# A fused transformer layer on one core: LoRA products and the first row maxima inside the last projections, the maxima turned by VectorE, and the first product with V of each pair of heads in halves

## The chip, the core and the metric

The kernel runs on one core of one Trainium2 chip. The metric is the device time of one execution in microseconds (us), lower is better. Engines are called by the names of the profile: PE is TensorE (matmuls and transposes), PEld its weight loads, DVE VectorE, ACT ScalarE, POOL GpSimd, SP SyncE, which here only issues DMAs.

## What is computed

One pre-norm transformer layer on 2 sequences of 1024 rows and 512 columns: attention with 32 query heads and 8 key/value heads of 16 columns, then a gated feed-forward part whose three weights each carry a LoRA term of rank 16. Everything is float32.

```python
def attn(x, w_q, w_k, w_v, w_o):              # x: 2 x 1024 x 512, 32 heads of 16, 8 KV heads
    q, k, v = x @ w_q, x @ w_k, x @ w_v       # cut into heads; k and v repeated 4 times
    scores = einsum('bhqd,bhkd->bhqk', q, k) / sqrt(16)
    weights = softmax(scores, axis=-1)
    return heads_joined(einsum('bhqk,bhkd->bhqd', weights, v)) @ w_o

def lora(x, w, a, b):                         # rank 16
    return x @ w.T + (x @ a.T) @ b.T

x = x + attn(layernorm(x), w_q, w_k, w_v, w_o)
z = layernorm(x)
hidden = silu(lora(z, gate_w, gate_a, gate_b)) * lora(z, up_w, up_a, up_b)    # 1376 columns
x = x + lora(hidden, down_w, down_a, down_b)
```

## The kernel before

The order of the work on each engine is written out by hand; engines meet at semaphores alone, and each engine takes its instructions in order, so an instruction that waits holds up all that stand behind it on its engine.

**Projections.** The 2048 rows are cut into 4 chunks of 512. `project(c)` computes 6 groups of 128 columns for a chunk (m = 0 to 3 for q, 4 for k, 5 for v). Each group is 12 matmuls of 512 columns into one PSUM bank (4 slices of the 512 input columns, and for each high by high, low by high and high by low parts; `product`, lines 1110 to 1112). ACT copies the high part of the result out (`qp`), DVE subtracts it for the low part (line 952), and SP stores both to DRAM and loads them again as rows of `qaug` and `kaug`, one tile for each pair of heads.

**LoRA.** The 35 products of the LoRA factors (`lora_product`, line 1177), which are later added to the feed-forward weights, go into banks 6 and 7 in turn; ACT copies each out to `w_sum` (line 750) before its bank is used again. 20 of them stand inside the last chunk's projections. The other 15 stand in a stretch of their own behind them, here called the tail, with 3 of the places below and the turning of the last chunk's v (`turn_v`).

**Attention.** It runs over 32 pairs of heads, and for each pair over 8 tiles of 128 keys, in 256 steps; 32 steps (4 pairs) are one turn of the loop, and r counts steps in it. A step (`step` of PE) issues four score matmuls (line 1247, 128 keys by 512 queries, for 2 heads and 2 halves of the queries), and ACT takes the exponential of each out of 3 banks in rotation (line 817). The products with V of the step before (8 matmuls' worth into bank 7, accumulated over the 8 tiles of keys) stand among them: `pv_half` (line 1272) puts one half of the columns behind the second and the other behind the fourth score matmul. For the first tile of a pair `pv` (line 1260) issues all at the end of the step, since the bank must first be emptied by ACT's `keep_o` (line 825, `o_raw`).

**Maxima.** Softmax subtracts each query's maximum over 1024 keys, computed ahead, 12 steps before its use. A unit of it is one tile of 128 queries of one head: two matmuls of 512 keys (`max_unit`, line 1140) into one of two slots of 2 banks, and one DVE reduction over the 1024 results (line 929) into a column of `negmax`. A step holds two units, one for each slot; a slot is written again when its reduction is done (`s_mred`). A pair has 16 units. When they are done (steps with r % 8 == 4), PE turns `negmax` (`turn_max`, line 1155) into a bank of the scores, ACT copies it to `mturned` (`keep_turned`, line 738), POOL splits it into high and low rows (lines 639 and 641), and SP places them with four small DMAs into rows 48 and 49 of each head's part of `qaug` (line 453), where the score matmul adds them in. The first 12 steps' worth of units (24 units, 12 *places*) has no attention to go beside: 3 places stand in chunk 2, 6 in chunk 3 and 3 in the tail.

In the last 12 steps there are no units and the output projection begins; behind them comes the feed-forward part.

Of the kernel before, what the change touches and what calls it, by code (L numbers as in the profile page):

```python
# [12 lines left out]
P = 128  # L13
# [26 lines left out]
MEAN_BEHIND = 4  # L40
LEAD = 12
# [4 lines left out]
T_STEP = 4  # L46
# [11 lines left out]
LAST_VT_BANK = 5  # L58
PIECE = WCOLS // PAIRS
LORA_A_COLS = 2 * D + HT * P  # L60
# [36 lines left out]
def build(nc, x, w_q, w_k, w_v, w_o, w_ffn, lora_a, lora_b, qs, ks, os_, rs, x2s, out):  # L97
    ctx = ExitStack()
    with ctx:
# [69 lines left out]
        mturned = at("mturned", [MAXUNITS, P], F32)  # L169
        ones = at("ones", [MAXUNITS, P], F32)  # L170
# [11 lines left out]
        negmax = [at(f"negmax{i}", [P, P], F32) for i in range(2)]  # L182
# [68 lines left out]
        s_mrows = sem("max_turned_kept")  # L251
# [73 lines left out]
        TAIL = 3  # L325
        PLACES = [(2, m) for m in range(3, 6)] + [(3, m) for m in range(6)] + [(CHUNKS, k) for k in range(TAIL)]
        BESIDE = {at: r for r, at in enumerate(PLACES, -LEAD)}
        LORA_TILES = len(lora_tiles)
        LORA_IN_TAIL = 5

        def lora_group(c, m, part):

            if c == CHUNKS - 1 and m > 0:
                return range(4 * m - 4 + 2 * part, 4 * m - 2 + 2 * part)
            if c == CHUNKS and part == 1:
                return range(20 + LORA_IN_TAIL * m, min(LORA_TILES, 20 + LORA_IN_TAIL * (m + 1)))
            return range(0)
# [4 lines left out]
        def vt_bank(c):  # L342
            return VT_BANK if c < CHUNKS - 1 else LAST_VT_BANK

# [9 lines left out]

        def turn_bank(r):

            return bank[4] if r < 0 else bank[score_bank(r + 1, 1)]
# [13 lines left out]
        def _(sp):  # L371
# [47 lines left out]
            for c in range(CHUNKS):  # L419
# [6 lines left out]
                for m in range(5):  # L426
# [34 lines left out]
            sp.wait_ge(s_ones1, 1)  # L461
            load_k(0, 1)
            place_max(0, 0)
            for r in range(2, 4):
                load_q(0, r)
            sp.wait_ge(s_qst[0], 16 * 3 * CHUNKS)
            sp.wait_ge(s_qst[1], 16 * 2 * CHUNKS)
            load_piece(0, 0)
# [113 lines left out]
        def _(pool):  # L582
# [45 lines left out]
            pool.memset(ones[:, :], 1.0).then_inc(s_ones1, 1)  # L628
            pool.memset(root[:, :], -0.5).then_inc(s_ones1, 1)
            pool.wait_ge(s_ones1, 4)  # L630

            def split_max(i, r):
# [8 lines left out]
                pool.tensor_tensor(mrows[par][1][:, :], mturned[:, :], mrows[par][0][:, :], ALU.subtract)\  # L641
# [85 lines left out]
        def _(a):  # L727
# [4 lines left out]
            def keep_turned(i, r):  # L732

                pair = r // KT + 1
                if not isinstance(i, int) or 4 * i + pair > 0:
                    a.wait_ge(s_split, 4 * i + pair)
                a.wait_ge(s_mturn, 4 * i + pair + 1)
                a.activation(mturned[:, :], turn_bank(r)[0:MAXUNITS, 0:P], ACT.Copy).then_inc(s_mrows, 1)  # L738

# [13 lines left out]
            def keep_v(c):  # L753
# [5 lines left out]
                             bank[vt_bank(c)].rearrange("p (t k d) -> p k t d", t=CT, k=KV_HEADS), ACT.Copy)\  # L759
# [20 lines left out]
            for c in range(CHUNKS):  # L780
                for m in range(5):
                    n = 5 * c + m
                    keep_lora(c, m, 0)
                    a.wait_ge(s_proj, 6 * c + m + 1)
# [12 lines left out]
                    keep_lora(c, m, 1)  # L797
                keep_lora(c, 5, 0)
                a.wait_ge(s_proj, 6 * c + 6)
                if c:  # L800
                    a.wait_ge(s_vback, c)
                a.activation(vt[:, :], bank[PROJ_BANKS[5]], ACT.Copy).then_inc(s_vt, 1)
                if BESIDE.get((c, 5)) == T_STEP - KT:
                    keep_turned(0, T_STEP - KT)
# [4 lines left out]
            for k in range(TAIL):  # L809
                keep_lora(CHUNKS, k, 1)  # L810
# [623 lines left out]
```

## Time and profile before

| | |
|---|---|
| median of 3 runs | 1217.3 us (1216.39 to 1220.19) |
| the profiled execution | 1216.91 us, of which the span of the trace is 1215.0 us |
| PE busy | 1185.9 us (98%) |
| DVE busy | 791.4 us (65%) |
| ACT busy | 695.1 us (57%) |
| POOL busy | 209.2 us (17%) |
| the chain of work that ended last | PE 90%, ACT 5%, DVE 2%, DMA 2% |

Busy time is the sum of an engine's instructions with overlaps counted once. The ends of matmuls are modelled, so a PE that is busy is not a PE at its peak: what it achieves is read from the distance between the starts of its matmuls. Times in rows are counted from the start of the span.

### The profile page before, as it was taken

How to read it: one execution, taken by the hardware profiler on the slowest of the kernel's cores; microseconds unless marked ns; L12 is line 12 of the kernel's file. 1: busy time of each engine (PE TensorE's matmuls, PEld its weight loads, DVE VectorE, ACT ScalarE, POOL GpSimd, SP SyncE). 2: the span in 40 equal slices, each digit the busy share in tenths (PEclk: the TensorE clock that was granted, in tenths of full speed). 3: DMA queues.
4: the chain of work that ended last, by engine and by line, in shares of the span. 5: the costliest groups of instructions: out<-in, count | busy, mean ns of one | idle time of the engine just before them, and what ended most of it. 6: DMA issues, size and time to landing. Idle time of an engine off the chain costs nothing.

```text
span 1215.0 us, 19933 instructions
## 1 busy us (share of the span) xinstructions
PE 1185.9 (98%) x8067; PEld 655.4 (54%) x8067; DVE 791.4 (65%) x822; ACT 695.1 (57%) x1295; POOL 209.2 (17%) x229
## 2 busy tenths in 40 slices
PE   5998999999999999999999999989999999999998
PEld 4775333333333333333333333458878887887886
DVE  6665899999999999999999999231242133123112
ACT  3335888888888888888888888452112112201111
POOL 4250212121212112121212122003002000200000
PEclk9997899999999999999999999999999999999999
DMA  7743112121212112121212122131004004001000
GB/s 235 220 152 106 35 46 76 34 77 45 60 51 65 57 47 64 55 68 38 72 46 75 35 63 77 58 127 58 1 39 170 1 35 154 21 18 57 30 1 35
DMA packets 44635, 82.06 MB, mean 68 GB/s; under 512 B 10624, under 2 KB 12672, under 8 KB 43904
## 3 DMA queue, kind: packets, MB, share of 16 engines
q1 hardware_dynamic: 44544, 80.79, 21.2%
q8 instruction: 64, 1.05, 0.4%
q14 instruction: 27, 0.22, 0.1%
HBM read 52.71 MB, written 27.53 MB: 66 GB/s over the span
## 4 chain that ended last, share of the span: by engine, by line
PE 90%; ACT 5%; DVE 2%; DMA 2%; issue 1%; SPq 0%; DVEq 0%; ACTq 0%
PE psum L1247 26%; PE psum L1272 18%; PE psum L1110 13%; PE psum L1112 13%; PE psum L1111 13%; PE psum L1260 4%; ACT probs L817 3%; ACT o_raw L825 1%; PE psum L1140 1%; PE psum L1177 1%; DMA q_parts<-qp 1%; PE psum L1155 1%; DMA w_raw<-w_q 1%; PE psum L1332 1%; DVE stats L893 0%
## 5 line engine op out<-in xcount | busy, mean ns | idle before, releaser
L929 DVE TENSOR_REDUCE negmax<-psum 128x1 f32<-128x1024 f32 x512 | 622.6, 1224 | 48.3 <-PE psum L1140 42.5
L817 ACT ACTIVATE probs<-psum 128x512 f32<-128x512 f32 x1024 | 555.3, 600 | 102.8 <-PE psum L1247 53.4
L1247 PE MATMUL psum<-qaug,kaug 50*128 50x512 f32 x1024 | 384.6, 450 | 7.4 <-ACT probs L817 1.8
L1140 PE MATMUL psum<-kaug,qaug 48*128 48x512 f32 x1024 | 384.6, 455 | 1.2 <-DVE negmax L929 1.2
L1247 PEld LDWEIGHTS psum<-qaug,kaug 50*128 50x128 f32 x1024 | 157.2, 185 | 241.9 <-ACT probs L817 205.9
L1272 PE MATMUL psum<-probs,v_cur 128*32 128x256 f32 x3392 | 271.2, 391 | 0.0
L863 ACT ACTIVATE act<-psum 128x512 f32<-128x512 f32 (+1 forms) x44 | 26.3, 597 | 285.9 <-PE psum L1112 285.9
L1049 DVE TENSOR_TENSOR act<-psum,act 128x512 f32<-128x512 f32 (+1 forms) x44 | 30.4, 692 | 240.4 <-ACT act L863 240.4
L1140 PEld LDWEIGHTS psum<-kaug,qaug 48*128 48x128 f32 x1024 | 153.8, 186 | 13.4 <-DVE negmax L929 9.7
L1272 PEld LDWEIGHTS psum<-probs,v_cur 128*32 128x32 f32 x3392 | 66.8, 108 | 150.0 <-issue 97.7
L1110 PE MATMUL psum<-z2h,w_hi 128*128 128x512 f32 (+1 forms) x352 | 138.9, 395 | 1.7 <-DVE z2l L1076 1.7
L1112 PE MATMUL psum<-z2l,w_hi 128*128 128x512 f32 (+1 forms) x352 | 138.8, 394 | 0.0
L1111 PE MATMUL psum<-z2h,w_lo 128*128 128x512 f32 (+1 forms) x352 | 138.1, 392 | 0.0
L639 POOL TENSOR_TENSOR mrows<-mturned,ones 16x128 fp32r<-16x128 f32 x32 | 14.7, 459 | 358.8 <-ACT mturned L738 358.8
L1110 PEld LDWEIGHTS psum<-z2h,w_hi 128*128 128x128 f32 (+1 forms) x352 | 65.2, 185 | 18.4 <-issue 2.6
L1111 PEld LDWEIGHTS psum<-z2h,w_lo 128*128 128x128 f32 (+1 forms) x352 | 65.4, 186 | 16.6
L1112 PEld LDWEIGHTS psum<-z2l,w_hi 128*128 128x128 f32 (+1 forms) x352 | 65.2, 185 | 16.5
L656 POOL TENSOR_TENSOR w_sum<-w_sum,stage 128x520 f32<-128x520 f32 x32 | 41.5, 1297 | 171.4 <-DMA stage<-w_ffn 171.4
L1110 PE MATMUL psum<-w_hi,hh 128*128 128x512 f32 (+1 forms) x176 | 69.9, 397 | 0.0
L1112 PE MATMUL psum<-w_lo,hh 128*128 128x512 f32 (+1 forms) x176 | 69.3, 394 | 0.0
L1111 PE MATMUL psum<-w_hi,hl 128*128 128x512 f32 (+1 forms) x176 | 69.2, 393 | 0.0
L1055 DVE TENSOR_TENSOR hl<-act,hh 128x512 fp32r<-128x512 f32 (+1 forms) x44 | 30.7, 698 | 30.2 <-ACT hh L866 30.2
(97 smaller groups left out, 903.4 us busy)
## 6 DMA issues: line engine op xcount, KB each, us to landing
qaug<-q_parts SPq DMA_DIRECT2D x192, 64.0 KB, 2.2
stage<-w_ffn SPq DMA_DIRECT2D x32, 260.0 KB, 2.8
q_parts<-qp SPq DMA_DIRECT2D x16, 512.0 KB, 3.3
o_sums<-o_raw SPq DMA_DIRECT2D x32, 256.0 KB, 2.0
kaug<-k_parts SPq DMA_DIRECT2D x96, 64.0 KB, 2.2
xin<-x SPq DMA_DIRECT2D x16, 256.0 KB, 3.7
o_in<-o_sums SPq DMA_DIRECT2D x16, 256.0 KB
den<-inverted_sums SPq DMA_DIRECT2D x16, 256.0 KB
```

The source lines that it names most:

```text
L656: pool.tensor_tensor(w_sum[:, cols], w_sum[:, cols], stage[par][:, :], ALU.add)\
L817: a.activation(probs[(r % 2) * 4 + s][:, :], bank[score_bank(r, s)], ACT.Exp, scale=SCALE)\
L929: v.tensor_reduce(negmax[pair % 2][:, col:col + 1], maxslot[q], AX_X, ALU.max, negate=True).then_inc(s_mred, 1)
L1049: v.tensor_tensor(act[h % 2][0:rows, :], slot(i, 1)[0:rows, :], act[h % 2][0:rows, :], ALU.mult).then_inc(s_free, 1)
L1055: v.tensor_tensor(hl[h % 2][0:rows, :], act[h % 2][0:rows, :], hh[h % 2][0:rows, :], ALU.subtract).then_inc(s_hl, 1)
L1110: pe.matmul(dst, lh, rh, start=first and t == 0, stop=False)
L1111: pe.matmul(dst, ll, rh, start=False, stop=False)
L1112: ins = pe.matmul(dst, lh, rl, start=False, stop=last and t == n - 1)
L1140: ins = pe.matmul(maxslot[q][:, half * 512:(half + 1) * 512], qaug[pair % 4][rows, qt * P:(qt + 1) * P], kaug[pair // 2 % 2][rows, half * ...
L1247: pe.matmul(bank[score_bank(r, s)], kaug[pair // 2 % 2][rows, kt * P:(kt + 1) * P], qaug[pair % 4][rows, half * CHUNK:(half + 1) * CHUNK], ...
L1260: ins = pe.matmul(bank[PVBANK][32 * s:32 * s + 32, :], v_cur[pair // 2 % 2][:, kt, :], probs[(r % 2) * 4 + s][:, :], start=kt == 0, stop=k ...
L1272: ins = pe.matmul(bank[PVBANK][32 * s:32 * s + 32, cols], v_cur[pair // 2 % 2][:, kt, :], probs[(r % 2) * 4 + s][:, cols], start=False, st ...
```

## The change

1. The 15 LoRA products and 3 places of the tail move into chunk 3's projections, and the tail is gone. Inside a group, `product` is now called for one slice at a time, with `lora_product` behind the first and third slice and behind the group, and places behind the second slice (part 0) and behind the group (part 1). Chunk 3 has 9 places in place of 6.
2. The last chunk's v is turned within the first step of attention, behind its first score matmul; ACT's copy of it (`keep_v`) stands behind its first exponential. It is kept in `z` on the way, since its old tile lies in `w_sum`.
3. `negmax` is 32 columns wide, and DVE turns it in four squares of 32 by 32 straight into `mturned`, behind the first reduction of the next pair. PE's transpose, ACT's copy and three waits of PE on them are gone; POOL's first instruction of the split is a copy, no product with ones.
4. The first product of a pair goes in halves too where there are units beside it: behind the third and the fourth score matmul of its step (`first_half = 2`).
5. SP loads the second `kaug` and the third and fourth `qaug` during chunk 3, behind the stores of its groups 0, 1 and 2, no longer behind the placing of the first maxima.

```diff
+TURN_UNIT = 0
-        TAIL = 3
-        PLACES = [(2, m) for m in range(3, 6)] + [(3, m) for m in range(6)] + [(CHUNKS, k) for k in range(TAIL)]
+        PLACES = [(2, 3, 1), (2, 4, 1), (2, 5, 1), (3, 0, 1), (3, 1, 0), (3, 1, 1), (3, 2, 1), (3, 3, 0), (3, 3, 1),
+                  (3, 4, 1), (3, 5, 0), (3, 5, 1)]
-        LORA_IN_TAIL = 5
+        LORA_COUNTS = [((3, m, part), 1 if (m, part) == (0, 2) else 2) for m in range(6) for part in range(3)]
+        V_BESIDE = {2: LORA_FIRST[3, 0, 2], 3: LORA_TILES}
...
+                    if c == CHUNKS - 1 and m == 0:
+                        sp.wait_ge(s_ones1, 1)
+                        load_k(0, 1)
+                    if c == CHUNKS - 1 and m in (1, 2):
+                        load_q(0, m + 1)
...
-                pool.wait_ge(s_mrows, n + 1)
-                pool.tensor_tensor(mrows[par][0][:, :], mturned[:, :], ones[:, :], ALU.mult).then_inc(s_mhi, 1)
+                pool.wait_ge(s_mturn, SQUARES * (n + 1))
+                pool.tensor_copy(mrows[par][0][:, :], mturned[0:MAXUNITS, :]).then_inc(s_mhi, 1)
...
-            keep_v(CHUNKS - 1)
-            for k in range(TAIL):
-                keep_lora(CHUNKS, k, 1)
...
-                if r % KT == T_STEP and not (isinstance(i, int) and i == TURNS - 1 and r > TURN - KT):
-                    keep_turned(i, r)
+                    if i == 0 and r == 0 and s == 0:
+                        keep_v(CHUNKS - 1)
...
+            def turn_max(n):
+
+                v.wait_ge(s_mred, MAXUNITS * (n + 1))
+                if n:
+                    v.wait_ge(s_split, n)
+                for g in range(SQUARES):
+                    square = slice(SQUARE * g, SQUARE * (g + 1))
+                    v.transpose(mturned[:, square], negmax[n % 2][square, :]).then_inc(s_mturn, 1)
...
                     v.tensor_reduce(negmax[pair % 2][:, col:col + 1], maxslot[q], AX_X, ALU.max,
                                     negate=True).then_inc(s_mred, 1)
+                    if unit == TURN_UNIT and 4 * i + pair > 0:
+                        turn_max(4 * i + pair - 1)
...
-            def turn_max(i, r):
-
-                pair = r // KT + 1
-                pe.wait_ge(s_mred, TURN_UNITS * i + MAXUNITS * (pair + 1))
-                if r >= 0:
-                    pe.wait_ge(s_exp, 4 * (TURN * i + r) + 3)
-                else:
-                    pe.wait_ge(s_res, 5 * CHUNKS)
-                pe.transpose(turn_bank(r)[:, 0:P], negmax[pair % 2][:, :], ident[:, :]).then_inc(s_mturn, 1)
...
-                        product(bank[PROJ_BANKS[m]], weights[:2], rows[:2], True, False)
+                        dst = bank[PROJ_BANKS[m]]
+                        product(dst, weights[0:1], rows[0:1], True, False)
                         lora_product(c, m, 0)
-                        product(bank[PROJ_BANKS[m]], weights[2:], rows[2:], False, True).then_inc(s_proj, 1)
+                        product(dst, weights[1:2], rows[1:2], False, False)
+                        if (c, m, 0) in BESIDE:
+                            max_units(BESIDE[c, m, 0])
+                        product(dst, weights[2:3], rows[2:3], False, False)
+                        lora_product(c, m, 1)
+                        product(dst, weights[3:4], rows[3:4], False, True).then_inc(s_proj, 1)
...
-                if s == 1 and kt == (T_STEP + 1) % KT and not (isinstance(i, int) and i == TURNS - 1 and r > TURN - KT):
-                    pe.wait_ge(s_mrows, 4 * i + (r - 1) // KT + 2)
...
-                halves = with_pv and units > 0 and (r - 1) % KT > 0
+                halves = with_pv and units > 0
+                first_half = 2 if (r - 1) % KT == 0 else 1
                 for s in range(4):
                     score(i, r, s)
                     if units:
                         max_unit(i, r, s // 2, s % 2)
                     if s < len(pieces):
                         project_first(pieces[s])
-                    if halves and s % 2:
-                        pv_half(i, r - 1, s // 2)
+                    if i == 0 and r == 0 and s == 0:
+                        turn_v(CHUNKS - 1)
+                    if halves and s == first_half:
+                        pv_half(i, r - 1, 0)
+                    if halves and s == 3:
+                        pv_half(i, r - 1, 1)
```

What this does to the order of PE at the end of the projections, before: L1140 with x4 is a place, L1155 turns the maxima of the first pair, L1177 are LoRA products, L1186 turns v, and L1247 is the first score of attention.

```order
L1112 MATMUL psum<-zl_59,wp_hi 128x512
L1140 MATMUL psum<-kaug_82,qaug_81 128x512 x4
L1155 MATMUL psum<-ident,negmax_105 128x128
L1177 MATMUL psum<-lb,la 128x512 x2
L1140 MATMUL psum<-kaug_82,qaug_81 128x512 x4
L1186 MATMUL psum<-ident,vt 128x128 x4
...
L1140 MATMUL psum<-kaug_82,qaug_81 128x512 x4
L1177 MATMUL psum<-lb,la 128x512 x5
L1140 MATMUL psum<-kaug_82,qaug_81 128x512 x4
L1177 MATMUL psum<-lb,la 128x512 x5
L1247 MATMUL psum<-qaug_80,kaug_82 128x512
```

The same place of the changed kernel, the second half of the last group and the first step (L1108 to L1110 are the projections there, L1138 places and units, L1163 LoRA products, L1174 turns v, L1233 are scores).

```order
L1138 MATMUL psum<-kaug_82,qaug_81 128x512 x4
L1108 MATMUL psum<-zh_58,wp_hi 128x512
L1109 MATMUL psum<-zh_58,wp_lo 128x512
L1110 MATMUL psum<-zl_59,wp_hi 128x512
L1163 MATMUL psum<-lb,la 128x512 x2
...
L1138 MATMUL psum<-kaug_82,qaug_81 128x512 x4
L1163 MATMUL psum<-lb,la 128x512 x2
L1233 MATMUL psum<-qaug_80,kaug_82 128x512
L1138 MATMUL psum<-kaug_82,qaug_81 128x512
L1174 MATMUL psum<-ident,z 128x128 x4
```

Two LoRA products stand between the last place and the first score, where a stretch of its own stood; the last two places are 6 projection matmuls and 2 LoRA products apart.

On DVE, the reductions (L929) of two pairs in attention before, with what each waits for in brackets.

```order
L929 TENSOR_REDUCE negmax_105<-psum 128x1 [waits max_scores,max_turned]
L929 TENSOR_REDUCE negmax_105<-psum 128x1 [waits max_scores] x15
L929 TENSOR_REDUCE negmax_106<-psum 128x1 [waits max_scores,max_turned]
L929 TENSOR_REDUCE negmax_106<-psum 128x1 [waits max_scores] x15
```

The same of the changed kernel (L922 are reductions, L914 the turning in squares).

```order
L922 TENSOR_REDUCE negmax_104<-psum 128x1 [waits max_scores]
L914 STREAM_TRANSPOSE mturned<-negmax_105 32x32 [waits max_rows_split,max_reduced]
L914 STREAM_TRANSPOSE mturned<-negmax_105 32x32 x3
L922 TENSOR_REDUCE negmax_104<-psum 128x1 [waits max_scores] x15
```

Behind the first reduction of each pair stand four transposes now, which wait for the last reduction of the pair before and for POOL's split of the maxima before those.

## Rows read from the trace of the kernel before

**Rows 1.** Page: the TensorE clock granted in 40 slices of the span
```profile
PEclk9997899999999999999999999999999999999999
```
**Rows 2.** Windows: start:end, its length, busy PE, PEld, DVE, ACT, POOL, clock, DMA
```profile
77.20:103.10 25.90, 25.90 (x120) 18.57 (x118) 17.13 (x17) 13.03 (x26) 1.64 (x5) 1.00 0.36 121
103.10:120.50 17.40, 13.72 (x36) 6.01 (x35) 9.43 (x8) 10.02 (x20) 0.97 (x3) 0.65 0.26 70
120.50:130.40 9.90, 9.87 (x48) 4.13 (x48) 6.36 (x6) 6.02 (x12) 3.30 (x4) 0.57 0.10 29
130.40:778.00 647.60, 642.67 (x5671) 239.78 (x5667) 601.14 (x506) 554.27 (x1048) 128.33 (x170) 1.00 0.20 58
```
**Rows 3.** Timeline of PE, chunk 3, a place: start, us, line, [idle before <-releaser]
```profile
84.13 0.39 PE L1111 MATMUL psum<-zh,wp_lo 128*128 128x512 f32 x1
84.36 0.39 PE L1112 MATMUL psum<-zl,wp_hi 128*128 128x512 f32 x1
84.67 0.73 PE L1140 MATMUL psum<-kaug,qaug 48*128 48x512 f32 x4
85.33 0.66 PE L1177 MATMUL psum<-lb,la 128*128 128x352 f32 x2
85.83 0.40 PE L1110 MATMUL psum<-zh,wp_hi 128*128 128x512 f32 x1
```
**Rows 4.** Timeline of PE, the tail and the first score
```profile
107.99 1.98 PE L1177 MATMUL psum<-lb,la 128*128 128x512 f32 x3 [0.65 <-ACT w_sum L750]
...
120.53 0.76 PE L1247 MATMUL psum<-qaug,kaug 50*128 50x512 f32 x1 [0.89 <-ACT w_sum L750]
```
**Rows 5.** Timeline of DVE, chunk 3, one group
```profile
94.28 0.69 DVE L952 TENSOR_TENSOR qp<-psum,qp 128x512 fp32r<-128x512 f32 x1 [1.51 <-ACT qp L790]
94.89 2.35 DVE L929 TENSOR_REDUCE negmax<-psum 128x1 f32<-128x1024 f32 x2
```
**Rows 6.** Timeline of PE, half a step inside a pair
```profile
192.48 0.49 PE L1140 MATMUL psum<-kaug,qaug 48*128 48x512 f32 x1
...
192.82 0.39 PE L1140 MATMUL psum<-kaug,qaug 48*128 48x512 f32 x1
193.14 0.64 PE L1272 MATMUL psum<-probs,v_cur 128*32 128x256 f32 x8
...
193.71 0.49 PE L1140 MATMUL psum<-kaug,qaug 48*128 48x512 f32 x1
```
**Rows 7.** Timeline of PE, the step with a pair's first product
```profile
187.17 0.49 PE L1247 MATMUL psum<-qaug,kaug 50*128 50x512 f32 x1
...
188.02 0.50 PE L1140 MATMUL psum<-kaug,qaug 48*128 48x512 f32 x1
...
189.02 1.06 PE L1260 MATMUL psum<-probs,v_cur 128*32 128x512 f32 x8
190.01 0.50 PE L1247 MATMUL psum<-qaug,kaug 50*128 50x512 f32 x1
```
**Rows 8.** Timeline of PE, around the turning of the maxima
```profile
196.17 0.49 PE L1247 MATMUL psum<-qaug,kaug 50*128 50x512 f32 x1
...
199.24 0.49 PE L1247 MATMUL psum<-qaug,kaug 50*128 50x512 f32 x1
```
**Rows 9.** Timeline of DVE, between the two places above
```profile
190.82 7.38 DVE L929 TENSOR_REDUCE negmax<-psum 128x1 f32<-128x1024 f32 x6 [0.43 <-PE psum L1140]
```
**Rows 10.** Timeline of DVE, chunk 1: four short instructions in a row
```profile
38.08 0.38 DVE L905 BATCH_NORM_AGGREGATE mv<-stats 128x2 f32<-128x6 f32 x4
```
**Rows 11.** Groups by line and shape, DVE: busy us, mean ns of one
```profile
L975 DVE RECIPROCAL sums<-sums 128x64 f32<-128x64 f32 x8 | 4.4, 544 | 3.4 <-DMA sums<-o_sums 3.4
L897 DVE RECIPROCAL rstd<-std 128x4 f32<-128x4 f32 x4 | 0.7, 178 | 1.5 <-ACT std L730 1.5
```
**Rows 12.** Timeline of ACT, the same step as rows 7
```profile
187.44 0.60 ACT L825 ACTIVATE o_raw<-psum 128x512 f32<-128x512 f32 x1
```
**Rows 13.** Instructions writing qaug, 195 to 206 us: min/median/max ns, first and last start
```profile
L453 SPq DMA_DIRECT2D qaug<-mrows x4: 635/638/641, 199.2 to 201.3; - x4
```

More of the change, by code:

```diff
@@ L45 @@
 T_BEHIND = 30
-T_STEP = 4
 PARTS = 4
@@ L181, in build @@
         cursor[0] = max(cursor[0], RP + 4 * (LORA_A_COLS + LORA_B_COLS))
-        negmax = [at(f"negmax{i}", [P, P], F32) for i in range(2)]
+        negmax = [at(f"negmax{i}", [P, SQUARE], F32) for i in range(2)]
         region(RP)
@@ L919, in low_rows @@
                         .then_inc(s_zl, 1)
+            def turn_max(n):
[5 more added lines that the diff above has]
+                    v.transpose(mturned[:, square], negmax[n % 2][square, :]).then_inc(s_mturn, 1)
             def max_step(i, r, units):
-                for q in units if isinstance(units, range) else range(units):
+                for q in range(units):
                     pair, unit = unit_of(r, q) // MAXUNITS, unit_of(r, q) % MAXUNITS
-                    if unit == 0 and (pair >= 2 or not isinstance(i, int) or i > 0):
-                        v.wait_ge(s_mturn, 4 * i + pair - 1)
                     v.wait_ge(s_max, TURN_UNITS * i + unit_of(r, q) + 1)
@@ L961, in _ @@
                         norm(c + 2)
-                    if (c, m) in BESIDE:
-                        max_step(0, BESIDE[c, m], range(1, 2))
-                if (c, 5) in BESIDE:
-                    max_step(0, BESIDE[c, 5], 2)
-            for k in range(TAIL):
-                max_step(0, BESIDE[CHUNKS, k], 2)
+                    beside(c, m, 1)
+                beside(c, 5, 0)
+                beside(c, 5, 1)
             def units_in(i, r):
@@ L1272, in pv_half @@
                     ins = pe.matmul(bank[PVBANK][32 * s:32 * s + 32, cols], v_cur[pair // 2 % 2][:, kt, :],
-                                    probs[(r % 2) * 4 + s][:, cols], start=False,
+                                    probs[(r % 2) * 4 + s][:, cols], start=kt == 0 and part == 0,
                                     stop=kt == KT - 1 and part == 1, skip_group_check=True)
@@ L1291, in project_first, with step @@
                     ins.then_inc(s_full, 1)
-            def step(i, r, with_pv=True, units=2, turned=True, pieces=()):
-                halves = with_pv and units > 0 and (r - 1) % KT > 0
+            def step(i, r, with_pv=True, units=2, pieces=()):
+                halves = with_pv and units > 0
+                first_half = 2 if (r - 1) % KT == 0 else 1
                 for s in range(4):
@@ L1359, in _ @@
                 first = O_PIECES * (r - O_STEP)
-                step(TURNS - 1, r, units=2 if r < TURN - LEAD else 0, turned=r < TURN - KT,
+                step(TURNS - 1, r, units=2 if r < TURN - LEAD else 0,
                      pieces=range(max(0, first), min(CT * DT, first + O_PIECES)))
```

94 lines of the change are left out of this document (40 added, 54 removed).

## The prediction

> **What bounds the kernel now.** I read the page first. PE is busy 98% of the span and makes 90% of the chain, so a gain must come out of the distances between PE's matmuls. The clock line shows two slices below 9, the fourth and fifth [rows 1]. The windows say what lies there: the tail, 103.1 to 120.5, at a mean granted clock of 0.65, and the first three steps of attention, to 130.4, at 0.57; before and after it is 1.00 [rows 2]. At 0.5 the engine is at 1.2 GHz, at 1.00 at 2.4. The last projections just before have no idle time (25.90 of 25.90), the tail has 3.7 us of it (17.40 less 13.72), where PE waits for ACT's copies of LoRA results and for reductions [rows 2, 4].
>
> Then attention at full clock, 647.6 us. Inside a pair the half step repeats every 1.23 us: 192.48 to 193.71 from one unit's matmul to the next [rows 6], and six reductions on DVE take 7.38, also 1.23 each [rows 9]. Which sets the pace? In chunk 3, where both units are ready, two reductions take 2.35 together [rows 5], so the second starts about 1.13 after the first. DVE could go at 1.13 and is kept at 1.23 by PE. DVE starts some 0.07 after PE's last matmul of the unit (192.82 + 0.39 = 193.21; the reduction starts at 190.82 + 2 x 1.23 = 193.28) [rows 6, 9]. PE is the bound, with little to spare on DVE.
>
> A pair would be 16 half steps, 19.68 us. Two places cost more. The step with a pair's first product runs from 187.17 to 190.01, 2.84 for 2.46: 0.38 lost [rows 7]. Around the turning of the maxima, two half steps and the transpose take 196.17 to 199.24, 3.07 for 2.46: 0.61 lost [rows 8]. Together 0.99 a pair; this is what the change can win there.
>
> **Part 1, the tail into chunk 3.** From the last projection matmul's start (84.36) over a place to the LoRA product (85.33) is 0.97, of which 0.23 is the matmul (84.13 to 84.36): a place costs 0.74. Two LoRA products cost 0.50 (85.33 to 85.83), 0.25 each [rows 3]. The moved work is 3 x 0.74 + 15 x 0.25 = 6.0 us at full clock. Without new waits chunk 3 ends at 103.1 + 6.0 = 109.1, where the first score stood at 120.53 [rows 4].
>
> There are new waits. A place fills both slots, and DVE needs 2.35 for them, plus 0.07 to start and about as much to report: 2.5. The next place inside the same or the next group comes after 6 projection matmuls and 2 LoRA products, 1.4 + 0.5, plus the 0.1 in which its first slot's matmul goes ahead: 2.0. Seven places (or the first step) follow so closely, and twice to four times the subtraction of the low parts, 0.6 on DVE [rows 5], stands between too. I take 0.5 to 0.6 each, 3.8 together: the first score at 112.9. ACT has 35 copies and the rest in these 36 us and is not the limit; the new chunk-3 products come in twos, with at least 3 matmuls between.
>
> The first score also needs the first pair's maxima. DVE turns them in group 3, and SP places them behind the store of group 4. Four issues of 0.64 [rows 13] and a landing are some 5 us; group 5 and its places take over 6. Priced at nothing, with a cover of about 1 us. SP's 18 loads of `qaug` and `kaug` stand now between the stores of chunk 3; the groups are 5 us apart and six loads take under 3.
>
> The first three steps took 9.9 at the low clock [rows 2]. At full clock they are 3 x 2.46 = 7.4, and I add 0.8, since the turning of v waits for the last LoRA copies and the first units for slots: 8.2. Step 3 begins at 121.1, where it began at 130.4: **a gain of 9.3**. Bounds: no new wait at all, 14; the clock low in these steps as before and 5 us of waits, 6.
>
> **Part 2, the transposes on DVE.** PE loses the transpose and its waits: 0.61 for 30 pairs, and perhaps 0.3 for the last, where no units stand. DVE gets four transposes of 32 by 32 a pair. The trace has none. Nearest rows: four aggregates of 2 to 6 columns occupy 0.38 from first start to last end [rows 10], that is under 0.07 from one to the next once they run; a short instruction alone takes 0.18 [rows 11]. With 32 columns at the reduction's 1.1 ns, 0.035, one transpose is 0.10 (as the row) to 0.18 (alone). I take 0.10, since the four stand in a row like the aggregates: 0.40, plus 0.03 for the wait.
>
> What does 0.43 of lateness do? A reduction ends at 193.28 + 1.22 = 194.50; PE writes that slot again at 192.48 + 2.46 = 194.94 [rows 6, 9]. Less 0.05 to report, PE does not notice the first 0.39. So 0.04 is lost, and the rest of the lateness melts by nearly 0.1 a reduction. With 0.18 each, 0.36 is lost. With 0.07 each, nothing.
>
> The rule that speaks against this is in the Trainium skill, VectorE: DVE Perf Modes, section on the TRN2 errata: the latency of SBUF is exposed between instructions, so many small tiles pay it each, with a measured fixed part of about 150 cycles. By it four transposes would take 0.76, an estimate from that page, the pair would lose 0.4, and the sum would be 1198 us in place of 1187. The aggregates in a row do not agree with it.
>
> One instruction stands badly: in six turns the reciprocal of the sums, 0.54 [rows 11], follows the same step's second reduction, so DVE is late by 0.4 and then 0.45 more. Before, the lost 0.61 hid it. Now 0.42 is lost, 6 times: 2.5.
>
> POOL and SP get the maxima sooner: DVE's transposes begin when the first reduction of the new pair ends, near 197.0, PE's began at 197.4 and ACT's copy stood behind it. The last placing DMA was issued at 201.3 [rows 13], and the pair's first score came five half steps after 199.24, at 205.4. No new wait.
>
> Sum of part 2: 30 x (0.61 - 0.04) + 0.3 - 2.5 = **14.9**.
>
> **Part 3, the first product in halves.** In the step of rows 7 the third unit matmul waits for its slot until 188.02. Then as inside a pair [rows 6]: a half product after 0.32 (192.82 to 193.14), at 188.34, for 0.57 (193.14 to 193.71), the fourth score at 188.91, the second half 0.34 later, the next step at 189.82. That is 0.19 less than 190.01. The bank must be emptied first: ACT's copy ends at 188.04 [rows 12], 0.3 before it is wanted. Gain 30 x 0.19 = **5.7**; bounds: nothing, or the whole 0.38, 11.
>
> **The sum.** 9.3 + 14.9 + 5.7 = 29.9. The profiled execution took 1216.9 (span 1215.0 and 1.9 around it), so 1187.0; the median of the runs is 0.4 above it: 1187.4.
>
> **Rivals.**
>
> *The transposes cost their full 0.18 each.* Then 0.36 is lost a pair and part 2 is 30 x 0.25 + 0.3 - 2.5 = 5.3; in all 20.3, 1197. For it speaks that each has a semaphore update and another start partition; against it the row of aggregates, which update one too.
>
> *The clock falls in the start again.* The tail had idle pieces of 0.65 and less (3.7 us in 17.4) and fell to the low clock with them; the new chunk 3 has 3.8 us in 36, the densest of it at its end. Then the steps cost 9.9 again and part 1 is about 6: 1191.
>
> *The halves bring nothing,* since they cost PE 2 x 0.57 and the whole 1.00 (189.02 to 190.01), and the copy out of the bank may come late: 1193.
>
> *Slower.* The squares could be slow on DVE like the reciprocal, whose 64 columns take 0.54, and not like an aggregate. Then four are 2.2, a pair loses 1.8, and all else gives 9.3 + 5.7 + 0.3 - 2.5 = 12.8 beside 30 x (0.61 - 1.8) = -36: slower by 23, 1240. The point from which it decides: 30 x (0.61 - loss) = -12.8, a loss of 1.04, a transpose of 0.35. Only the reciprocal speaks for it.
>
> **How the numbers follow.** The forecast has a chance of 0.47, the full price 0.24, the low clock 0.11, the halves without gain 0.08, the slow squares 0.05; 0.05 is left for a better case, with aggregates' price and half the waits, 1181. The likeliest gives 1187.4. The range of 1181 to 1201 leaves out the slow squares and a mixture of full price and low clock. A measurement of this kernel can tell about 0.3%, 3.7 us, from no change: faster by more 0.92, within it 0.03, slower 0.05.
>
> **What would show it.** Right: no stretch between the last projection and the first score, the first score near 113; clock 9 in all slices behind the start; reductions of a pair 1.23 apart but for one gap of about 1.6 with four transposes in it; pairs (ACT's copy of `o`) 19.9 apart, where they are 20.7; no wait of PE for a maximum over 0.1 but in six steps. Wrong: transposes over 0.15 apart, waits of the units' matmuls for reductions in each pair; or a first score beyond 116. The largest term is part 2, so the price of a transpose makes the prediction wrong first.

## The result, and the profile after

| | before | after |
|---|---|---|
| median | 1217.65 us (20 executions, 1213.8 to 1228.93) | 1208.34 us (20 executions, 1203.12 to 1220.91) |
| ratio of the times | | 0.9912, 95% interval 0.9888 to 0.9937 |
| the profiled execution | 1216.91 us | 1213.13 us |

The change makes the kernel faster by 0.9%. I had forecast 1187.4 us, 2.5%, with a range of 1181 to 1201: the direction was right, the size was not, and the time lies outside the range. Each execution of the same kernel shows its own granted clock for TensorE, and that explains most of the width: in the 20 executions of after the mean over the span goes from 1.00 (1203 to 1205 us) to 0.983 (1218 to 1221 us). Before was never at 1.00 over its span: its 58 executions beside the experiments stand between 0.971 and 0.996.

The page of after, first the busy time of the engines, then the clock in 40 slices, the engines' shares of the chain, and DVE's reductions:

```profile
PE 1190.9 (98%) x8283; PEld 660.3 (55%) x8283; DVE 804.6 (66%) x950; ACT 687.9 (57%) x1263; POOL 203.9 (17%) x228
...
PEclk9999699999999999999999999999999999999999
...
PE 95%; DVE 2%; DMA 1%; ACT 1%; issue 0%; SPq 0%; DVEq 0%; ACTq 0%
...
L922 DVE TENSOR_REDUCE negmax<-psum 128x1 f32<-128x1024 f32 x512 | 613.3, 1217 | 28.7 <-PE psum L1138 27.1
```

One slice is still below 9 [rows 1 had two]. The windows of after (start:end, length, then busy time of PE, PEld, DVE, ACT and POOL, granted clock, DMA) say where:

```profile
77.20:103.10 25.90, 25.52 (x108) 16.75 (x108) 18.72 (x22) 15.57 (x30) 1.29 (x5) 1.00 0.44 130
103.10:113.00 9.90, 9.90 (x40) 5.71 (x38) 6.76 (x8) 6.08 (x12) 0.00 (x0) 1.00 0.24 80
113.00:117.70 4.70, 4.04 (x23) 1.96 (x25) 4.05 (x4) 4.35 (x9) 2.82 (x4) 1.00 0.23 61
117.70:141.60 23.90, 23.90 (x138) 7.51 (x130) 14.20 (x16) 11.46 (x21) 4.59 (x8) 0.50 0.05 13
141.60:770.00 628.40, 627.70 (x5766) 237.80 (x5762) 600.43 (x614) 536.33 (x996) 119.29 (x165) 1.00 0.21 59
```

The longer chunk 3 runs at full clock to its end. Then the first steps of attention have short gaps (4.70 us with 4.04 busy), and from 117.7 on the clock is at half for 23.9 us, although PE is busy without a break. In the profile of before the two low stretches were those of [rows 2], by their mean clocks some 20.7 us at half (17.40 x 0.70 + 9.90 x 0.86); this execution of after has moved the loss, not removed it. The timeline of PE in after shows the start of attention and the pace at half clock:

```profile
110.80 0.98 PE L1138 MATMUL psum<-kaug,qaug 48*128 48x512 f32 x4
111.71 0.73 PE L1163 MATMUL psum<-lb,la 128*128 128x512 f32 x2
112.37 0.50 PE L1233 MATMUL psum<-qaug,kaug 50*128 50x512 f32 x1
...
115.27 0.49 PE L1233 MATMUL psum<-qaug,kaug 50*128 50x512 f32 x1 [0.28 <-ACT probs L803]
...
117.01 0.50 PE L1138 MATMUL psum<-kaug,qaug 48*128 48x512 f32 x1 [0.17 <-DVE negmax L922]
...
124.33 0.79 PE L1138 MATMUL psum<-kaug,qaug 48*128 48x512 f32 x1
...
126.49 0.79 PE L1138 MATMUL psum<-kaug,qaug 48*128 48x512 f32 x1
```

The first score starts at 112.37 (forecast 112.9; [rows 4] had 120.53). A half step takes 124.33 to 126.49, 2.16, where it takes 1.23 at full clock, so each us at half clock loses 1 - 1.23 / 2.16 = 0.43: 23.9 us lose 10.3.

Then a whole step with a pair's first product (answers to [rows 7]), and the half step behind the turning (answers to [rows 8]), again PE's timeline:

```profile
187.50 0.49 PE L1233 MATMUL psum<-qaug,kaug 50*128 50x512 f32 x1
...
188.07 0.39 PE L1233 MATMUL psum<-qaug,kaug 50*128 50x512 f32 x1
188.34 0.50 PE L1138 MATMUL psum<-kaug,qaug 48*128 48x512 f32 x1
188.77 0.64 PE L1263 MATMUL psum<-probs,v_cur 128*32 128x256 f32 x8
189.34 0.49 PE L1233 MATMUL psum<-qaug,kaug 50*128 50x512 f32 x1
...
189.77 0.64 PE L1263 MATMUL psum<-probs,v_cur 128*32 128x256 f32 x8
190.34 0.49 PE L1233 MATMUL psum<-qaug,kaug 50*128 50x512 f32 x1
...
197.72 0.49 PE L1138 MATMUL psum<-kaug,qaug 48*128 48x512 f32 x1
...
198.94 0.50 PE L1233 MATMUL psum<-qaug,kaug 50*128 50x512 f32 x1
199.37 0.50 PE L1138 MATMUL psum<-kaug,qaug 48*128 48x512 f32 x1
...
200.60 0.49 PE L1138 MATMUL psum<-kaug,qaug 48*128 48x512 f32 x1
```

The step with the first product takes 187.50 to 190.34, 2.84: exactly what it took before. The half step behind the turning takes 198.94 to 200.60, 1.66 in place of 1.23: 0.43 lost, because the unit's matmul stands at 199.37, 0.43 behind the score at whose side it belongs. DVE's timeline (answers to [rows 9]) and the group of the squares say why:

```profile
189.90 7.38 DVE L922 TENSOR_REDUCE negmax<-psum 128x1 f32<-128x1024 f32 x6 [0.39 <-PE psum L1138]
197.31 0.89 DVE L914 STREAM_TRANSPOSE mturned<-negmax 32x32 f32<-32x32 f32 x4
198.14 8.17 DVE L922 TENSOR_REDUCE negmax<-psum 128x1 f32<-128x1024 f32 x7
```

```profile
L914 DVE STREAM_TRANSPOSE mturned<-negmax 32x32 f32<-32x32 f32 x128 | 25.6, 200 | 3.7
L971 DVE RECIPROCAL sums<-sums 128x64 f32<-128x64 f32 x8 | 4.4, 553 | 3.5 <-DMA sums<-o_sums 3.3
```

Four squares put the next reduction off from 197.31 to 198.14, by 0.83, where I had reckoned with 0.43. One takes 0.20, and they start 0.23 apart ((0.89 - 0.20) / 3). The seven reductions behind them are late and catch up: 8.17 us, where seven at the pace of PE would take 8.6. PE's own view of waits does not name this: between 200 and 770 us it lists only 0.7 us, all of it waits for `probs`, since the modelled ends of the matmuls ahead cover the gap. The waits of the weight loads (PEld) in the same stretch do. Each line has the us in all, the times and the longest; the first is after, the second before, the third the kernel wide below, where DVE is not late:

```profile
PEld psum L1138 <- DVE negmax L922: 12.3, 53, 0.3
PEld psum L1140 <- DVE negmax L929: 6.2, 27, 0.2
PEld psum L1137 <- DVE negmax L921: 6.1, 27, 0.2
```

After has 26 waits for a reduction more than the others (53 for 27), about one for each of the pairs in these 570 us. How much PE loses by one is read from the distances between starts.

A pair (from one copy of `o` to the next) is now 19.68 + 0.38 + 0.42 = 20.48 us, where it was 20.69 and where I forecast 19.9. Every fourth pair, at the turn of the loop, takes 0.21 more, in every kernel here (20.90 before); lengths of pairs below are those of the others.

### The profile page after: what moved, and what is told of

Same layout as the page of the kernel before. It is cut to its first block, busy times and chain, and to the rows that moved or that the text cites. A ratio compares the mean times of both kernels' runs of the same rounds, so it can differ in the third digit from the quotient of the medians.

```text
span 1211.3 us, 20365 instructions
## 1 busy us (share of the span) xinstructions
PE 1190.9 (98%) x8283; PEld 660.3 (55%) x8283; DVE 804.6 (66%) x950; ACT 687.9 (57%) x1263; POOL 203.9 (17%) x228
## 4 chain that ended last, share of the span: by engine, by line
PE 95%; DVE 2%; DMA 1%; ACT 1%; issue 0%; SPq 0%; DVEq 0%; ACTq 0%
PE psum L1233 27%; PE psum L1263 23%; PE psum L1108 13%; PE psum L1110 13%; PE psum L1109 13%; PE psum L1138 4%; PE psum L1251 1%; DMA q_parts<-qp 1%; PE psum L1163 1%; DMA w_raw<-w_q 1%; PE psum L1324 1%; DVE stats L879 0%; ACT w_sum L740 0%; PE psum L1120 0%; ACT probs L803 0%; DVE z L898 0%
## 5 line engine op out<-in xcount | busy, mean ns | idle before, releaser
L922 DVE TENSOR_REDUCE negmax<-psum 128x1 f32<-128x1024 f32 x512 | 613.3, 1217 | 28.7 <-PE psum L1138 27.1
L1233 PE MATMUL psum<-qaug,kaug 50*128 50x512 f32 x1024 | 386.8, 454 | 2.5 <-ACT probs L803 2.5
L1138 PE MATMUL psum<-kaug,qaug 48*128 48x512 f32 x1024 | 380.2, 453 | 0.3 <-DVE negmax L922 0.2
L1263 PE MATMUL psum<-probs,v_cur 128*32 128x256 f32 x3888 | 315.7, 397 | 0.0
L1233 PEld LDWEIGHTS psum<-qaug,kaug 50*128 50x128 f32 x1024 | 158.5, 187 | 231.3 <-ACT probs L803 200.5
L1263 PEld LDWEIGHTS psum<-probs,v_cur 128*32 128x32 f32 x3888 | 76.9, 108 | 171.3 <-issue 120.3
L1138 PEld LDWEIGHTS psum<-kaug,qaug 48*128 48x128 f32 x1024 | 153.3, 187 | 20.6 <-DVE negmax L922 15.7
L1108 PE MATMUL psum<-z2h,w_hi 128*128 128x512 f32 (+1 forms) x352 | 139.0, 395 | 1.7 <-DVE z2l L1074 1.7
L1110 PE MATMUL psum<-z2l,w_hi 128*128 128x512 f32 (+1 forms) x352 | 138.8, 394 | 0.0
L1108 PEld LDWEIGHTS psum<-z2h,w_hi 128*128 128x128 f32 (+1 forms) x352 | 65.2, 185 | 18.4 <-issue 2.6
L1110 PEld LDWEIGHTS psum<-z2l,w_hi 128*128 128x128 f32 (+1 forms) x352 | 65.3, 185 | 16.5
L637 POOL CAST mrows<-mturned 16x128 fp32r<-16x128 f32 x32 | 9.0, 281 | 366.8 <-DVE mturned L914 366.8
L1108 PE MATMUL psum<-w_hi,hh 128*128 128x512 f32 (+1 forms) x176 | 69.9, 397 | 0.0
L1110 PE MATMUL psum<-w_lo,hh 128*128 128x512 f32 (+1 forms) x176 | 69.4, 394 | 0.0
```

Source lines behind the costliest of these rows:

```text
L922: v.tensor_reduce(negmax[pair % 2][:, col:col + 1], maxslot[q], AX_X, ALU.max, negate=True).then_inc(s_mred, 1)
L1108: pe.matmul(dst, lh, rh, start=first and t == 0, stop=False)
L1110: ins = pe.matmul(dst, lh, rl, start=False, stop=last and t == n - 1)
L1138: ins = pe.matmul(maxslot[q][:, half * 512:(half + 1) * 512], qaug[pair % 4][rows, qt * P:(qt + 1) * P], kaug[pair // 2 % 2][rows, half * ...
L1233: pe.matmul(bank[score_bank(r, s)], kaug[pair // 2 % 2][rows, kt * P:(kt + 1) * P], qaug[pair % 4][rows, half * CHUNK:(half + 1) * CHUNK], ...
L1263: ins = pe.matmul(bank[PVBANK][32 * s:32 * s + 32, cols], v_cur[pair // 2 % 2][:, kt, :], probs[(r % 2) * 4 + s][:, cols], start=kt == 0 a ...
```

## The experiments

Each kernel was timed beside the kernel before on the same chip. Ratios are to before timed beside it; its median was 1217.94 us beside whole, peturn, startonly and wide, 1218.97 beside fill, hole and the two widefill kernels, and 1217.26 beside peturnfill and startonlyfill.

### Taking the parts of the change apart

**whole**: only the halves are taken back.

```diff
-                halves = with_pv and units > 0
-                first_half = 2 if (r - 1) % KT == 0 else 1
+                halves = with_pv and units > 0 and (r - 1) % KT > 0
+                first_half = 1
```

> The changed kernel with the first product of a pair whole again, at the end of its step, as before. Theory: the halves bring nothing, because a half product behind a single score and unit matmul starts 0.43 us after it and not 0.32, so the step stays 2.84 us long: pairs (ACT's copy of o to the next) stay 20.48 us apart, and the time is that of the changed kernel at the same granted clock. Rival: the halves bring the 0.19 us a pair that was forecast and something else of the change takes it: pairs 20.67 apart, about 6 us slower.

Measured: 1206.47 us (1203.16 to 1221.25, 12 executions), ratio 0.9896 (0.9865 to 0.9928). Pairs take 20.49, with the halves 20.48. The halves bring nothing. This kernel's profiled execution (1205.89 us) happened to have no low clock in the start: first score at 112.95 and step 3 at 121.71, against my forecast of 112.9 and 121.1. PE had the same short waits there as after has at 115.27 and 117.01:

```profile
115.86 0.49 PE L1233 MATMUL psum<-qaug,kaug 50*128 50x512 f32 x1 [0.28 <-ACT probs L803]
...
117.59 0.49 PE L1138 MATMUL psum<-kaug,qaug 48*128 48x512 f32 x1 [0.16 <-DVE negmax L922]
...
121.71 0.49 PE L1233 MATMUL psum<-qaug,kaug 50*128 50x512 f32 x1
```

**peturn**: the maxima of 31 pairs are turned by PE and copied by ACT again, with their waits; the new start and the halves stay.

```diff
-                    if unit == TURN_UNIT and 4 * i + pair > 0:
-                        turn_max(4 * i + pair - 1)
+                    if unit == 0 and 4 * i + pair == 1:
+                        turn_max(0)
...
+                pe.transpose(turn_bank(r)[:, 0:P], negmax[pair % 2][:, :], ident[:, :]).then_inc(s_mturn, 1)
...
+                a.activation(mturned[0:MAXUNITS, :], turn_bank(r)[0:MAXUNITS, 0:P], ACT.Copy).then_inc(s_mrows, 1)
```

> The changed kernel with the maxima turned by PE, ACT and three waits again for 31 of the 32 pairs (the first pair's maxima are still turned by DVE, in chunk 3). Theory: DVE's four squares cost 0.83 us in a row and make PE wait 0.42 us a pair, where PE's transpose cost 0.61; so pairs are 20.69 us apart here and 20.48 with the squares, and the time is 5 to 6 us above the changed kernel's at the same clock. Rival: the squares cost PE as much as the transpose did, and the shorter pair is due to the halves: pairs stay 20.48.

Measured: 1214.61 us (1207.97 to 1231.08, 12 executions), ratio 0.9944 (0.9907 to 0.9981). Pairs take 20.68, 0.20 more than after, as expected; the median is 6.3 above after's, a little more than the 5 to 6 expected.

**startonly**: both edits together, so that only the new start is left.

> Only the new start (LoRA products and places inside chunk 3, attention at once): the maxima of 31 pairs turned by PE, first products whole. Theory: pairs 20.69 us apart as before, the first score at 112 to 113 us where it stood at 120.5; at full clock throughout the time is 1209, and each us spent at the lower clock in attention adds 0.43 us. Rival: the start itself gives nothing in the end, since the lower clock takes the 8 us back in every execution: 1216 to 1218.

Measured: 1210.0 us (1207.37 to 1215.57, 12 executions), ratio 0.9903 (0.9872 to 0.9935). Pairs take 20.69. The new start alone gives 7.9 us of median, most of what the whole change gives. That peturn stands 4.6 us above it, with pairs of the same length, shows how much the clock of the single execution blurs such comparisons; the fillers below remove that.

### The price of a square

**wide**: one transpose for all four squares. The instruction transposes each 32 by 32 block of a 128 by 32 tile in place of its partitions, so POOL splits a tile of 128 by 32, and SP places it with 8 small DMAs a pair in place of 4.

```diff
-                for g in range(SQUARES):
-                    square = slice(SQUARE * g, SQUARE * (g + 1))
-                    v.transpose(mturned[:, square], negmax[n % 2][square, :]).then_inc(s_mturn, 1)
+                v.transpose(mturned[:, :], negmax[n % 2][:, :]).then_inc(s_mturn, 1)
...
-                for head in range(2):
+                for g in range(SQUARES):
...
+                        sp.dma_start(dst.rearrange("h (q g j) -> h q g j", g=SQUARES, j=SQUARE)[:, :, g, :],
+                                     mrows[r % 2][part][SQUARE * g:SQUARE * g + MAXUNITS, :].bitcast(F32))\
```

> The changed kernel with one DVE transpose of 128 by 32 for each pair in place of four of 32 by 32; POOL splits 128 by 32, and SP places the maxima with eight DMAs of 16 by 32 in place of four of 8 by 128. Theory: one transpose takes 0.2 to 0.25 us however many partitions it has, DVE is then late by less than the 0.39 us that a slot allows, and PE loses nothing at the turning: pairs 20.06 to 20.1 us apart, about 12 us faster than the changed kernel at the same clock, 1190 to 1192 at full clock. Rival: eight DMA issues of 0.64 us come too late for the next pair's first score: a wait of PE for the maxima at the start of each pair, up to 1 us, and no gain.

Measured: 1195.88 us (1188.95 to 1203.81, 6 executions), ratio 0.9792 (0.9744 to 0.9839). Pairs take 20.06, 0.42 less than after and 0.63 less than before. DVE's timeline in wide:

```profile
190.64 0.20 DVE L913 STREAM_TRANSPOSE mturned<-negmax 128x32 f32<-128x32 f32 x1
190.77 8.57 DVE L921 TENSOR_REDUCE negmax<-psum 128x1 f32<-128x1024 f32 x7
...
252.26 0.54 DVE L970 RECIPROCAL sums<-sums 128x64 f32<-128x64 f32 x1
252.72 10.70 DVE L921 TENSOR_REDUCE negmax<-psum 128x1 f32<-128x1024 f32 x9
```

```profile
L913 DVE STREAM_TRANSPOSE mturned<-negmax 128x32 f32<-128x32 f32 x32 | 6.5, 202 | 0.0
```

A transpose of 128 by 32 takes 202 ns and one of 32 by 32 takes 200: the price is one of the instruction, and does not grow with its partitions from 32 to 128 (its columns were not varied). The next reduction follows 0.13 after the transpose has begun, well within the 0.39 of slack that I had found, and PE loses nothing. The reciprocal (252.26), which puts a reduction off as in after, costs nothing here: the pairs that hold it take 20.05 or 20.06 like the others.

### The clock in the start

**fill**: nine matmuls, whose results nobody uses, in PE's gaps of the first two steps (with the waits that they need for their operands and their bank, not shown).

```diff
+            def fill(n):
+                for _ in range(n):
+                    pe.matmul(bank[PVBANK][:, :], wo_hi[:, 0, 0:P], wo_hi[:, 0, :], start=True, stop=True)
...
                     if i == 0 and r == 0 and s == 0:
+                        fill(2)
                         turn_v(CHUNKS - 1)
+                    if i == 0 and r == 0 and s == 2:
+                        fill(1)
+                    if i == 0 and r == 0 and s == 3:
+                        fill(2)
+                    if i == 0 and r == 1 and s < 2:
+                        fill(2)
```

> Nine matmuls of 128x512 whose results nobody uses stand in the gaps of TensorE in the first steps of attention (112 to 117 us in the kernel after); nothing is left out. Theory: the granted clock falls at 117 to 118 us because TensorE had gaps just before, so with the gaps filled the records show 1.00 from 112 to 142 us in all or nearly all executions; then the median is 1203 to 1206 us and no run is above 1212. Rival: the gaps have nothing to do with it; then the clocks of the executions scatter as in the kernel after (0.98 to 1.00), the median is 1209 to 1211 us, above it by the 1 to 2 us of the added matmuls.

Measured: 1205.73 us (1205.34 to 1207.16, 6 executions), ratio 0.9882 (0.9842 to 0.9923). All six stand at a clock of 0.999 or 1.00, and the spread is 1.8 us where it was 17.8. The fillers are not free: step 3 begins at 123.57, where it began at 121.71 in whole, and the executions of after at a clock of 1.00 are up to 2.6 us faster than this median (1203.12). The same windows as those of after, in fill:

```profile
113.00:117.70 4.70, 4.66 (x21) 2.43 (x20) 3.62 (x4) 3.48 (x8) 2.21 (x3) 1.00 0.26 80
117.70:141.60 23.90, 23.90 (x220) 9.01 (x220) 21.61 (x22) 19.89 (x37) 5.28 (x8) 1.00 0.13 40
```

PE now issues 220 instructions between 117.70 and 141.60, where after issued 138.

**hole**: the opposite, a wait that makes PE stand still before the first score (1.60 us in the trace).

```diff
             pe.wait_ge(s_res, 5 * CHUNKS)
+            pe.wait_ge(s_mred, 2 * LEAD)
```

> The kernel after, but TensorE waits for all 24 first maxima before the first score, so that it stands still some 2 us longer there; nothing is left out. Theory: the gap makes the granted clock fall in nearly every execution and earlier, for some 10 to 25 us: median 1212 to 1220 us. Rival: the clock falls by chance: the median is 1210 to 1211 us, above the kernel after by the 2 us of the wait alone, with executions of full clock as often as there.

Measured: 1212.62 us (1206.92 to 1216.08, 12 executions), ratio 0.993 (0.9901 to 0.9959). No execution reached 1.00 over its span: the clocks lie between 0.987 and 0.997, where 6 of the 20 of after stand at 0.998 to 1.000. The windows of hole:

```profile
113.00:118.00 5.00, 3.02 (x15) 1.40 (x14) 3.31 (x4) 3.42 (x7) 1.08 (x2) 1.00 0.37 107
118.00:124.80 6.80, 6.80 (x37) 2.54 (x37) 4.44 (x4) 3.69 (x7) 2.31 (x3) 0.50 0.01 2
```

With the gap all 12 executions fell, where 14 of 20 of after did; by chance alone at that rate 12 of 12 would come about once in 70 times. The fall comes no earlier than in after (118.0 for 117.7), against my expectation. The low stretch of the profiled execution is short, 6.8 us, but this is the second fastest of the twelve: a mean of 0.987 to 0.997 over 1207 to 1216 us is some 7 to 32 us at half clock (an estimate, 2 x (1 - clock) x time), eight of them between the 10 and 25 that I expected. How long the clock stays low was not explained by these runs.

### Each part again, with the clock held

The same nine fillers stand in four more kernels, so that what is left between them is the edit.

**peturnfill** and **startonlyfill**:

> The kernel of the run peturn (31 maxima turned by TensorE and ScalarE as before, halves kept) with the nine filling matmuls of the run fill; nothing is left out. With the granted clock at 1.00 in both, its distance to fill is the price of the turning alone. Theory: DVE's squares cost 0.42 us a pair and spare 0.61, so 29 pairs of 20.68 instead of 20.48 to 20.56 are 4 to 6 us: 1209.5 to 1212 us. Rival: the distance between peturn and the kernel after was the clock, and the turning is worth my forecast of 17 us less the halves: 1217 us or more.

> The kernel of the run startonly (only the new start; turning and first product as before) with the nine filling matmuls; nothing is left out. Theory: the halves bring nothing, so it stands within 1 us of peturnfill, 1209.5 to 1212 us. Rival: the halves bring part of my 5.7 us: 2 us or more above peturnfill.

Measured: peturnfill 1210.2 us (1209.79 to 1210.95, 7 executions), ratio 0.9933 (0.9906 to 0.9959); startonlyfill 1209.45 us (1208.04 to 1210.64, 6), ratio 0.9921 (0.9894 to 0.9949). The turning on DVE is worth 1210.2 - 1205.7 = 4.5 us. Fill was timed on another chip, so this difference needs a second witness, and the traces are one: from ACT's first copy of `o` to its last it is 657.54 us in peturnfill (139.22 to 796.76) and 653.40 in fill (138.90 to 792.30), 4.1 less, and the first copy is 0.3 earlier. The halves are worth nothing: the kernel without them has a median 0.75 lower, with ranges that overlap, and needs 657.73 from first to last copy, 0.2 more.

**widefill** and **widefillwhole**, the latter with the first product whole:

> The one 128x32 transpose for each maximum (as in the run wide) and the nine filling matmuls (as in the run fill); nothing is left out. Theory: both gains stand side by side, pairs of 20.06 us and a granted clock of 1.00 in the start: 1189 to 1192 us. Rival: the filling brings nothing: 1195 to 1198 us.

> As widefill, but the pair's first product whole instead of in two halves. Theory: behind a single pair the half costs as much as it saves, as in the comparison of the kernel after with the run whole, also when DVE is not late: pairs 20.06 to 20.08 us and a median within 1 us of widefill. Rival: with DVE in time the halves give back the 0.19 us a pair that I forecast: pairs 20.25 us and a median 5 to 6 us above widefill.

Measured: widefill 1192.53 us (1191.32 to 1193.09, 6 executions), ratio 0.9772 (0.9732 to 0.9812); widefillwhole 1191.69 us (1190.94 to 1194.41, 6), ratio 0.9768 (0.9723 to 0.9813). Both have pairs of 20.06 or 20.07. Widefill's median lies just above the 1189 to 1192 expected, widefillwhole's 0.84 below it. So the halves bring nothing where DVE is in time, too: the rival, that they had been hidden behind DVE's lateness, is out. These two are the best versions found, 1.3 and 1.4% below after and 2.3% below before.

## Why the prediction was wrong

**What held.** PE is the bound and its distances carry the gain. The new start: first score at 112.37 for 112.9, the chunk at full clock to its end, step 3 at 121.71 for 121.1 where the clock stays up (whole). Also what was to be won by taking the turning off PE: 0.61 a pair forecast, 0.63 measured in wide. And the slack of DVE, 0.39: with 0.83 of lateness it would let through 0.44, and 0.42 to 0.43 were lost.

**Failed: the price of a transpose (part 2).** The prediction took 0.10 each, four in 0.40, "since the four stand in a row like the aggregates" [rows 10]. They take 0.20 each and start 0.23 apart, and put the next reduction off by 0.83. The aggregates were a wrong neighbour: what their row shows is another operation's pace, and the transposes do not overlap in that way. What came is nearly the rival "the transposes cost their full 0.18 each", to which I gave 0.24: it had 0.36 lost a pair and 1197 us. The sign that I had named, transposes over 0.15 apart, came too. I had 0.04 lost a pair where 0.42 is: 30 x 0.38 = 11.4 us. The reciprocals cost less than my 2.5: in after the pair with one takes 20.91 (0.43 more), and the next gives 0.13 back (20.56, where a fourth pair takes 20.69 otherwise), 0.3 in each of six turns, 1.8. Part 2 was to give 14.9 and gives 4.5 with the clock held (peturnfill less fill); 14.9 - 11.4 + 0.7 is 4.2.

The rule of the Trainium skill that I weighed and set aside, VectorE: DVE Perf Modes, section on the TRN2 errata, gave nearly what came: a fixed part paid by each instruction, four transposes in 0.76 and a loss of 0.4 a pair, estimates from its figures; the trace has 0.83 and 0.42. Its remedy, one large tile in place of many small ones, is what wide does.

**Failed: the half product after 0.32 (part 3).** I took the step's half products "as inside a pair" [rows 6], 0.32 behind the unit's second matmul. There the half product stands behind two pairs of score and unit. Here it stands behind a single one, and starts 0.43 behind it (188.34 to 188.77, and 189.34 to 189.77). From the third unit to the next step that is 0.43 + 0.57 + 0.43 + 0.57 = 2.00; before it was 1.99, from [rows 7] 188.02 to 190.01. The timeline of PE in the kernel before has the row between them, which I did not use:

```profile
188.59 0.50 PE L1247 MATMUL psum<-qaug,kaug 50*128 50x512 f32 x1
```

From this score to the product of [rows 7] at 189.02 is 0.43 too, behind a single pair. The bank is not the reason: ACT's copy of `o` in after starts at 187.77 and takes 0.60, so it ends 0.4 before the first half product and 1.4 before the second, and both stand 0.43 behind their pair. Why a single pair costs 0.11 more than the second of two no run here shows. I had weighed "the halves bring nothing" at 0.08, for two other reasons: PE's price of the halves, which is part of what came, and a late copy out of the bank, which did not come. 5.7 us became nothing (0.2 us in the traces of peturnfill and startonlyfill, -0.75 in their medians).

**Half right: the clock in the start (part 1).** At full clock the part holds: step 3 moved from 130.4 to 121.71, 8.7 us for the 9.3 forecast. But the sum took full clock in the first steps for granted. The rival "the clock falls in the start again" had a chance of 0.11 and was to cost 3 us. It does happen in most executions (14 of 20 have a clock of 0.997 or less over the span), for up to about 40 us (2 x 0.017 x 1203); in the profiled one it costs 10.3. The rival's price failed because it let the low clock end with the third step, 9.9 us; it lasted 23.9. (By its own terms part 1 would then have been 130.4 - 112.9 - 9.9 = 7.6, not 6.) What sets it off is what I had named as a term and not as a risk: the 0.8 us of small gaps in the first three steps. Filled, the clock stays up (31 of 31 executions of the five kernels with fillers at 0.998 or more); widened, it fell each time (12 of 12 of hole at 0.997 or less). The gaps alone do not decide: whole's profiled execution had the same ones and stayed at full clock. startonly, with part 1 alone, is 7.9 us below before, where part 1 was to give 9.3.

**The sum.** At full clock 8.7 for the start, 4.4 for the turning (4.1 and 0.3, from the traces of peturnfill and fill) and nothing for the halves give 13.1; executions of after at a clock of 1.00 over the span take 1203.1 to 1205.0, 11.9 to 13.8 less than the 1216.9 of before's profiled one. Of this the low clock takes back 0 to 18 us, by execution, and the medians differ by 9.3. In the profiled execution it takes most: between the first copy of `o` and the last after is 4.4 us shorter than before, but the first copy comes 0.7 later (146.81 for 146.07), where it comes 7.2 earlier in fill.

```profile
146.07 0.61 ACT L825 ACTIVATE o_raw<-psum 128x512 f32<-128x512 f32 x1
146.81 0.60 ACT L811 ACTIVATE o_raw<-psum 128x512 f32<-128x512 f32 x1
138.90 0.60 ACT L811 ACTIVATE o_raw<-psum 128x512 f32<-128x512 f32 x1
```

These are ACT's first copy of `o` in before, after and fill. The last one stands at 803.82, 800.12 and 792.30.

## What to carry to other kernels

Before several small instructions go to an engine that is nearly the bound, price one by a row of the same operation, or take the time of a short instruction that stands alone as its price (0.18 here, for 0.20 measured); if only neighbours of other operations exist, that price deserves the larger chance. Then ask whether one instruction over all partitions does the work of the four: here it took the same 0.20 us, and was worth 13 us (widefill for fill).

When a step's pace is taken over from elsewhere, the same matmuls must stand ahead of it: here a product behind one pair of score and unit started 0.43 behind it, behind the second of two pairs 0.32.

When the clock of a stretch matters, count the gaps of PE at the change from one stage to the next, fill them with matmuls whose results are thrown away, and compare variants with the fillers in all of them: the spread of a kernel fell from 18 us to between 1 and 4, and differences of a few us became readable.

## What the runs showed of the hardware that I had not expected

A DVE transpose of 32 by 32 takes 200 ns and one of 128 by 32 takes 202 ns (128 and 32 instructions), and four in a row take 0.89 from first start to last end: they start 0.23 apart, so nothing of one is hidden behind the next. A reduction behind a transpose starts 0.13 after it (190.64 and 190.77 in wide).

The clock fell among PE's short gaps or shortly behind them (at 117.7 in after, whose last gap ends at 117.01; at 118.0 in hole, where one ends), and it stayed at half for 23.9 us in one execution while PE had no idle time at all in that stretch, though in hole 6.8 us sufficed. In the profiled executions of startonly, wide and peturn it fell at 116.3, 118.2 and 119.2 and stayed at half for 10.2, 10.2 and 13.7 us. The Trainium skill, TensorE: Matmul & The Clock Gate, Part 1, says that the activity is judged in a free-running rhythm that does not begin with the kernel, so that the place of a transition varies; that the fall stands anywhere from 116.3 to 119.2 in five kernels with nearly the same start, and is missing in whole's with the same gaps, agrees with it, and no run here shows why 23.9 us of busy PE did not bring the clock back sooner.
